# Attention kernel on Trainium2: query stacks in halves, side tasks at an even share, largest hyperbolic scores by transfers

## The chip, the cores and the metric

The kernel runs on one core of a Trainium2 chip. The time is the device time of one execution in microseconds; lower is better. Five engines work side by side and meet at semaphores: PE (matrix products), ACT (functions, exponentials), DVE and POOL (elementwise work and reductions), SP (here it only issues DMAs). PE writes to PSUM, in banks of 512 floats per partition; ACT and DVE read PSUM, POOL does not.

## The reference

```
x: (4, 2048, 256);  16 heads of width 16;  q, k rotated
y = x + layernorm(attention(layernorm(x)))
    heads 0-5   softmax(q k / 4)           causal
    heads 6-9   hyperbolic: scores 1 / (1e-6 + dis),
                dis = sqrt(1/c) arccosh(max(-c (q k - tq tk), 1 + 1e-7)), tq = sqrt(1/c + |q|^2)
    heads 10-15 softmax(4 qn kn), qn and kn of length one
out = y + layernorm(soft_moe(layernorm(y)))    16 experts, 256 slots
```

All is in float32. The three head kinds are reordered into four groups of four heads: STD (plain, 4 heads of the first kind), MIX (two of the first, two of the last kind), COS (four of the last kind) and HYP (the four hyperbolic ones).

## The kernel before

There are three stages: `block_project` (layernorm, products with the weights, rotation; parts of q and k in bfloat16 go to DRAM), `block_attend` (attention, 417 to 2992 us of the profile) and `block_experts` (the rest). The change concerns the second.

**Two streams.** Queries are cut into four tiles of 512 (`qt`), keys into blocks of 128 (`kb`); causal masking leaves 40 units (qt, kb) per group and batch (`UNITS`). The plain groups run in the order COS, MIX, STD: 120 units per batch, each in two half slots of two heads. One half slot is a *slot*: 240 per batch, 960 in all. In each slot PE makes the scores of two heads for the next slot (line 1114), ACT takes the exponential (line 1241), and every second slot PE multiplies with the values (line 1138). Beside it run the hyperbolic units, in pairs: 80 pairs, each stretched over about twelve slots, at fixed places from the slot of its root (`STEPS_AT`): root, then distance (4, 5), logarithm (6, 7), inverse (9, 10), values (14, 15). PE makes the scores and DVE takes them to the tile A (a `take`, lines 1169 and 1448), POOL squares (1308), ACT takes the root (1249), DVE and POOL add it, a half each (1409, 1313), ACT takes a logarithm twice (1256, 1262) and an exponential of the negative (1268), POOL subtracts the largest score M (1323), ACT takes the exponential (1273).

**Side tasks.** A softmax needs a row maximum. For STD, half of MIX and HYP it comes from score products made once more the other way round: a `chunk` is one PE product of 128 queries by up to 512 keys into a side bank (1156) and one DVE reduction (1436); 400 of them per batch (160 HYP, 160 STD, 80 MIX). For the plain groups a `split` cuts the maxima into bfloat16 parts and `rows` writes them into rows 96 to 98 of the query stack. For HYP the least of the arguments goes through a chain of small steps on DVE and ACT (`least_a`, `largest_scores`) to the largest score, per query one number; four `spread` tasks then bring it to all 128 partitions as M: PE multiplies the number, broadcast, with a unit matrix (1185), DVE copies (1459). This is done 16 times, once per batch and query tile. All side products share two PSUM banks (`sbank`): PE waits for DVE to have emptied the bank used two tasks ago, and PE, ACT, DVE and POOL each take their instructions in the order in which they are written.

**The plan.** `side_plan` lays the tasks out over the slots ahead of time. Fixed ones (takes, spreads, untransposes) come first; the chunks follow by due slot, each not before its stacks are loaded (`stack_ready`). A slot takes chunks as long as an estimate of DVE's time stays below 0.87 of an estimate of ACT's time in that slot (`SIDE_SHARE`), and in the first six slots below 3 us (`EARLY_US`).

**The stacks.** Keys and queries lie in SBUF as stacks of 102 rows, loaded from DRAM by nine DMAs for each half of a query stack and six for a key stack. Three query stacks exist: one for HYP, two that the plain groups take in turn. A half is loaded when the scores of the half that lay there are made; SP waits for that in program order, at the slots of `LOAD_Q` and `LOAD_K` (a pair of slots for the two halves). SP goes through the slots in order too; it waits mostly for the untransposed outputs that it stores.

Of the kernel before, what the change touches and what calls it, by code (L numbers as in the profile page):

```python
# [26 lines left out]
P = 128  # L27
# [41 lines left out]
LOAD_Q = {STD_G: (26, THIRD + 2), COS_G: (THIRD + 26, 2 * THIRD + 2), MIX_G: (2 * THIRD + 26, 2), HYP_G: (90, 12)}  # L69
# [5 lines left out]
SIDE_SHARE, EARLY_US, EARLY = 0.87, 3.0, 6  # L75
TAKE_US, ADD_US, CHUNK_US, CHUNK_COL, SPLIT_US, MISC_US = 0.68, 1.5, 0.17, 1.04e-3, 0.3, 0.69
# [41 lines left out]
def stack_ready(b, g, qt):  # L118

    half = qt // 2  # L120
    if b == 0:
        return LOAD_Q[STD_G][half] + 14 if g == STD_G else 0
    keys = (b if g in (MIX_G, STD_G) else b - 1) * BSLOT + LOAD_K[g] + 16
    early = g == HYP_G or (g, half) == (MIX_G, 0)
    queries = (b if not early or (g, half) == (HYP_G, 1) else b - 1) * BSLOT + LOAD_Q[g][half] + 14
    return max(keys, queries)
# [24 lines left out]
def side_plan(passes, where):  # L151
# [11 lines left out]
    for b in range(B):  # L163
        for qt in range(NQT):
            m = (b * NU + UNITS.index((qt, 0))) // 2
            s = where["inverse1", m - 1] + 5 if m else where["inverse0", 0] - 3
            assert s + 1 <= where["inverse0", m]
# [29 lines left out]
    s, left = 0, EARLY_US  # L197
    split_at = {}
    while tiles:
        ready = [t for t in tiles if t[2] <= s]  # L200
        if not ready:
            s += 1
            left = SIDE_SHARE * scalar_time(passes, s) - load[s]
            continue
        tile = min(ready, key=lambda t: t[:2])
        tiles.remove(tile)
        for task in tile[3]:
# [17 lines left out]
BANKED = ("chunk", "rows", "spread", "untranspose", "take")  # L225
# [97 lines left out]
def load_queries(sp, k, d, b, g, at, half, i):  # L323

    _, to, row, rows = Q_ROWS[i]
    t = slice(half * T // 2, (half + 1) * T // 2)
    part = d["parts_h"][b, 0, G * g:G * g + G, :, t]
# [4 lines left out]
    sp.dma_start(k["QS"][at][to:to + rows, :, t], src).then_inc(k["q_loaded"][at][half], 16)  # L332
# [6 lines left out]
def block_project(nc, k, d):  # L339
# [3 lines left out]
    with ctx:  # L343
# [55 lines left out]
        with nc.Block() as block:  # L399
            @block.sync  # L400
            def _(sp):
# [14 lines left out]
                for m in range(NGRP + 2):  # L416
# [21 lines left out]
                    if m >= NT // U + 3:  # L438
                        for g, i in early_k[:1]:
                            load_keys(sp, k, d, 0, g, first_at[g], i)  # L440
                        for g, half, i in early_q[:4]:
                            load_queries(sp, k, d, 0, g, first_at[g], half, i)
# [3 lines left out]
                for g, half, i in early_q:  # L446
                    load_queries(sp, k, d, 0, g, first_at[g], half, i)
# [415 lines left out]
HYP_DVE, HYP_ACT = 5, 5  # L863


def block_attend(nc, k, d):
# [16 lines left out]
    k_at, k_nth, q_at, q_nth, v_at, v_nth = {}, {}, {}, {}, {}, {}  # L883
    place = {HYP_G: 0, COS_G: 1, MIX_G: 2, STD_G: 3}
    for b in range(B):
# [4 lines left out]
        for i, g in enumerate((COS_G, MIX_G, STD_G)):  # L890
            v_at[b, g], v_nth[b, g] = (3 * b + i) % 2, (3 * b + i) // 2 + 1
            q_at[b, g], q_nth[b, g] = 1 + (3 * b + i) % 2, (3 * b + i) // 2 + 1
        v_at[b, HYP_G], v_nth[b, HYP_G] = 2, b + 1
        q_at[b, HYP_G], q_nth[b, HYP_G] = 0, b + 1
# [3 lines left out]
    with ctx:  # L898
# [6 lines left out]
        def sem(name):  # L905
# [14 lines left out]
        mhyp = sb("mhyp", [P, NT, G])  # L920
        hw = sb("hw", [P, 2, NT, G])
# [15 lines left out]
        storing = sem("storing")  # L937
        rz_ready, split_step, least_done, hyp_dve, hyp_act, mask_step = map(
            sem, ["rz_ready", "split_step", "least_done", "hyp_dve", "hyp_act", "mask_step"])
        sq_done, root_done, sum_dve, sum_pool, ln2_done, ln3_done, rec_done, sub_done = map(  # L940
            sem, ["sq_done", "root_done", "sum_dve", "sum_pool", "ln2_done", "ln3_done", "rec_done", "sub_done"])

# [22 lines left out]
        with nc.Block() as block:  # L965
            @block.sync
            def _(sp):
# [5 lines left out]
                def load_q(b, g, half):  # L973

                    for i in range(Q_DMAS):
                        load_queries(sp, places, d, b, g, q_at[b, g], half, i)
# [27 lines left out]

                for i in range(2):
                    sp.sem_inc(y_stored[i], 16)
                assert k_at[0, COS_G] == q_at[0, COS_G] == 1 and k_at[0, HYP_G] == q_at[0, HYP_G] == 0
# [7 lines left out]
                load_q(0, MIX_G, 1)  # L1015
# [7 lines left out]
                def paced_q(at, b, g, half):  # L1023

                    i, rest = divmod(at - LOAD_Q[g][half], PACE["q"])
                    if rest == 0 and 0 <= i < Q_DMAS:
                        load_queries(sp, places, d, b, g, q_at[b, g], half, i)

                for s in range(SLOTS_ALL):
# [15 lines left out]

                    if b < B:
                        for half in range(2):
                            if at == LOAD_Q[STD_G][half]:
                                wait_scores(b, COS_G, half)
                            paced_q(at, b, STD_G, half)  # L1050
                    if b + 1 < B:
# [3 lines left out]
                        if at == LOAD_Q[HYP_G][0]:  # L1055
                            wait_scores(b, HYP_G, 0)
                        paced_q(at, b + 1, HYP_G, 0)
                        for half in range(2):
                            if at == LOAD_Q[COS_G][half]:
                                wait_scores(b, MIX_G, half)  # L1060
                            paced_q(at, b + 1, COS_G, half)
# [3 lines left out]
                        if at == LOAD_Q[MIX_G][0]:  # L1065
                            wait_scores(b, STD_G, 0)
                        paced_q(at, b + 1, MIX_G, 0)
                    if 0 < b < B:
                        if at == LOAD_Q[MIX_G][1]:
                            wait_scores(b - 1, STD_G)  # L1070
                        paced_q(at, b, MIX_G, 1)
                        if at == LOAD_K[MIX_G]:
                            wait_scores(b - 1, STD_G)
                        paced_k(at, b, MIX_G)
                        if at == LOAD_Q[HYP_G][1]:
                            wait_scores(b - 1, HYP_G)
                        paced_q(at, b, HYP_G, 1)
                        if at == LOAD_K[STD_G]:
                            wait_scores(b - 1, HYP_G)
# [1128 lines left out]
```

## Time and profile before

| | us |
|---|---|
| median of 3 runs (lowest, highest) | 3573.96 (3569.93, 3581.12) |
| the profiled execution | 3583.43 |
| its span, first to last instruction | 3581.6 |
| ACT busy in the span | 2818.6 (79%) |
| PE busy | 2740.7 (77%) |
| DVE busy | 2478.4 (69%) |
| POOL busy | 2031.7 (57%) |

Times in the profile are us from the start of the span. The busy share is an average over three stages with different limits, so the stretches are to be read one by one. A wait is put down to what ended it, with its engine and line.

### The profile page before, as it was taken

To read this page: it belongs to the slowest core of one execution; us is meant where nothing else is said; L and a number is where in the kernel's file an instruction comes from. 1 tells how busy PE (TensorE), PEld (TensorE's weight loads), DVE (VectorE), ACT (ScalarE), POOL (GpSimd) and SP (SyncE) were. 2 spreads that over 40 slices of the span, in tenths; PEclk is the share of its full clock that TensorE was granted. 3 is DMA by queue.
4 is the path that set the end of the run, shared out by engine and by line. 5 is a ranking of instruction groups with operands and counts; after the bars stand their busy time and mean duration, and the time that the engine had idled before them with its cause. 6 is when DMAs were issued, how large, how long until landed. Compare 5 with 4: busy or idle time off the path is not lost. (4 is left out here: it accounts for less than half of the span.)

```text
span 3581.6 us, 43770 instructions
## 1 busy us (share of the span) xinstructions
PE 2740.7 (77%) x15484; PEld 1190.2 (33%) x15484; DVE 2478.4 (69%) x4407; ACT 2818.6 (79%) x3164; POOL 2031.7 (57%) x1434
## 2 busy tenths in 40 slices
PE   6777688888867788876788788778888765678776
PEld 3445332222213232221222222122222212567665
DVE  6888678877735878874488777547888733565562
ACT  4566489989998989989999989999998995343441
POOL 4555356766766666666767657676676762120221
PEclk9888789899878998898899898888989977877876
DMA  3355710202005030110403002040000004001100
GB/s 89 115 138 134 174 21 2 52 10 38 13 2 85 4 49 12 29 24 2 75 13 49 12 4 49 2 75 13 19 4 4 5 2 134 24 18 53 47 24 24
DMA packets 140458, 147.01 MB, mean 41 GB/s; under 512 B 49105, under 2 KB 118353, under 8 KB 140241
## 3 DMA queue, kind: packets, MB, share of 16 engines
q1 hardware_dynamic: 140240, 144.22, 18.2%
q8 instruction: 124, 2.03, 0.3%
q14 instruction: 94, 0.76, 0.1%
HBM read 91.76 MB, written 52.43 MB: 40 GB/s over the span
## 5 line engine op out<-in xcount | busy, mean ns | idle before, releaser
L1436 DVE TENSOR_REDUCE b_mxp<-b_side 128x1 f32<-128x512 f32 (+3 forms) x1600 | 900.8, 606 | 240.9 <-PE b_side L1156 117.6
L1308 POOL TENSOR_TENSOR b_EH<-b_A 128x1024 f32<-128x1024 f32 (+3 forms) x320 | 521.1, 1639 | 820.8 <-DVE b_A L1448 820.4
L1241 ACT ACTIVATE b_E<-b_score 128x1024 f32<-128x1024 f32 x960 | 845.5, 897 | 175.3 <-PE b_score L1118 97.5
L1323 POOL TENSOR_TENSOR b_A<-b_A,b_M 128x1024 f32<-128x1024 f32 (+3 forms) x320 | 674.7, 2125 | 13.2 <-ACT b_A L1268 13.1
L1448 DVE TENSOR_SCALAR b_A<-b_side 128x512 f32<-128x512 f32 (+1 forms) x640 | 381.5, 633 | 259.8 <-PE b_side L1169 256.3
L1138 PE MATMUL b_out<-b_E,b_V 128*17 128x512 f32 (+3 forms) x3840 | 525.2, 622 | 1.2 <-ACT b_E L1241 1.2
L1409 DVE TENSOR_TENSOR b_A<-b_A,b_EH 128x1024 f32<-128x1024 f32 (+3 forms) x160 | 339.7, 2160 | 100.2 <-ACT b_EH L1249 100.1
L1156 PE MATMUL b_side<-b_KS,k_QS 102*128 102x512 bf16 (+3 forms) x800 | 288.7, 382 | 139.4 <-DVE b_mxp L1436 108.3
L1313 POOL TENSOR_TENSOR b_A<-b_A,b_EH 128x1024 f32<-128x1024 f32 (+3 forms) x160 | 388.5, 2448 | 7.0 <-ACT b_EH L1249 7.0
L1262 ACT ACTIVATE b_A<-b_A,k_eps_dis,k_root 128x1024 f32<-128x1024 f32 (+1 forms) x320 | 351.8, 1155 | 0.0
L1273 ACT ACTIVATE b_A<-b_A 128x2048 f32<-128x2048 f32 (+3 forms) x160 | 265.0, 1656 | 13.1 <-POOL b_A L1328 7.7
L1256 ACT ACTIVATE b_A<-b_A 128x2048 f32<-128x2048 f32 (+3 forms) x160 | 265.9, 1662 | 8.1 <-POOL b_A L1313 7.7
L1249 ACT ACTIVATE b_EH<-b_EH,k_m_one 128x2048 f32<-128x2048 f32 (+3 forms) x160 | 270.7, 1739 | 1.0
L1268 ACT ACTIVATE b_A<-b_A 128x2048 f32<-128x2048 f32 (+3 forms) x160 | 265.0, 1657 | 0.0
L1114 PE MATMUL b_score<-b_QS,k_KS 102*128 102x512 bf16 (+3 forms) x640 | 196.7, 380 | 76.3 <-ACT b_E L1241 76.0
L1114 PE MATMUL b_score<-k_QS,b_KS 102*128 102x512 bf16 (+3 forms) x640 | 206.6, 401 | 60.0 <-ACT b_E L1241 59.5
L1647 POOL TENSOR_TENSOR c_XN<-c_XN,c_beta 128x256 f32<-128x256 f32 x64 | 57.6, 931 | 340.2 <-DVE c_XN L1728 340.2
L1156 PEld LDWEIGHTS b_side<-b_KS,k_QS 102*128 102x128 bf16 x800 | 77.9, 100 | 396.3 <-DVE b_mxp L1436 281.9
L476 POOL TENSOR_TENSOR a_QK<-a_T 128x256 f32<-128x256 f32 x64 | 83.3, 1301 | 149.5 <-DVE a_T L552 149.5
L1118 PE MATMUL b_score<-k_identb,k_neg_lowb 128*128 128x128 bf16 x768 | 167.4, 237 | 0.0
L1138 PE MATMUL b_out<-b_A,b_V 128*17 128x512 f32 (+3 forms) x1280 | 161.7, 580 | 1.4 <-ACT b_A L1273 1.4
L1156 PE MATMUL b_side<-k_KS,k_QS 102*128 102x512 bf16 (+3 forms) x320 | 119.7, 393 | 52.2 <-DVE b_mxp L1436 39.1
(230 smaller groups left out, 4906.7 us busy)
## 6 DMA issues: line engine op xcount, KB each, us to landing
parts<-a_TS SPq DMA_DIRECT2D x32, 768.0 KB
k_QS<-parts SPq DMA_DIRECT2D x120, 128.0 KB
b_QS<-parts SPq DMA_DIRECT2D x72, 128.0 KB
v_dram<-a_V SPq DMA_DIRECT2D x16, 544.0 KB, 3.0
b_V<-v_dram SPq DMA_DIRECT2D x16, 544.0 KB, 4.7
a_X<-x SPq DMA_DIRECT2D x16, 512.0 KB, 6.6
y_dram<-b_YT SPq DMA_DIRECT2D x64, 128.0 KB, 2.0
c_Y<-y_dram SPq DMA_DIRECT2D x16, 512.0 KB, 6.8
```

Of the source, the lines that this page charges most:

```text
L1114: ins = t.matmul(score[half][:, x, c0:QT], KS[k_at[b, g]][0:KROWS, h, kb * P:(kb + 1) * P], QS[q_at[b, g]][0:KROWS, h, qt * QT + c0:(qt + ...
L1138: ins = t.matmul(obank[hyp][32 * h:32 * h + PW, c0:QT], V[:, v_at[b, g], kb, PW * h:PW * h + PW], probs[:, h, c0:QT], start=(kb == 0), sto ...
L1156: ins = t.matmul(out[:, 0:wide], QS[q_at[b, g]][0:KROWS, h, q:q + P], KS[k_at[b, g]][0:KROWS, h, c * QT:c * QT + wide], start=True, stop=n ...
L1241: a.activation(E[:, n % 2, 2 * half:2 * half + 2, c0:QT], score[half][:, :, c0:QT], ACT.Exp).then_inc(e_ready, 1)
L1249: a.activation(x, x, ACT.Sqrt, bias=k["m_one"][:, :]).then_inc(root_done, 1)
L1262: ins = a.activation(x, x, ACT.Ln, bias=k["eps_dis"][:, :], scale=k["root"][:, h:h + 1])
L1308: g_.tensor_tensor(hyp_tile(EH, n, half), x, x, ALU.mult).then_inc(sq_done, 1)
L1313: g_.tensor_tensor(x, x, hyp_tile(EH, n, 1), ALU.add).then_inc(sum_pool, 1)
L1323: ins = g_.tensor_tensor(x, x, M[:, hh, c0:QT], ALU.subtract)
L1409: v.tensor_tensor(x, x, hyp_tile(EH, n, 0), ALU.add).then_inc(sum_dve, 1)
L1436: v.tensor_reduce(mxp[:, j * G + h, c:c + 1], src[:, 0:wide], AX_X, ALU.min if g == HYP_G else ALU.max).then_inc(side_free, 1)
L1448: v.tensor_scalar(A[:, u // 2 % 2, u % 2, h, c0:QT], src[:, c0:QT], ARG_MIN, None, ALU.max).then_inc(side_free, 1)
```

## The change

- **Query stacks.** The six halves are now six places: three for the plain groups in turn (COS, MIX, STD, half by half) and three for HYP. `query_place` says where a half lies and how often the place has been filled by then. HYP's halves of the next batch are loaded at slots 132 and 146 of a batch (before: 90, and 12 of the next); MIX's at 2 and 26, STD's at 82 and 106 and COS's at 162 and 186.
- **The share.** A slot no longer takes up to 0.87, but the least share that, kept from here on, gets all tasks done three slots before they are due.
- **Largest scores.** The four spreads become one `turn`: PE transposes 16 numbers per partition to 16 rows of 128, DVE copies these to MT, SP stores them to DRAM (8 KB) and, in the next slot's place, loads them back to all 128 partitions as M (1 MB in SBUF). POOL's first subtraction waits for that load, SP for POOL's last subtraction with the old M. The turn stands one slot earlier than the spreads did.
- **1e-6** is added as the bias of ACT's logarithm, not by a DVE instruction.

```
-LOAD_Q = {STD_G: (26, THIRD + 2), COS_G: (THIRD + 26, 2 * THIRD + 2), MIX_G: (2 * THIRD + 26, 2), HYP_G: (90, 12)}
+LOAD_Q = {MIX_G: (2, 26), STD_G: (THIRD + 2, THIRD + 26), HYP_G: (132, 146), COS_G: (2 * THIRD + 2, 2 * THIRD + 26)}
+Q_PLACES = {"plain": ((1, 0), (1, 1), (2, 0)), "hyp": ((0, 0), (0, 1), (2, 1))}
...
+def query_place(b, g, half):
+    if g == HYP_G:
+        n, some = 2 * b + half, Q_PLACES["hyp"]
+    else:
+        n, some = 6 * b + 2 * (COS_G, MIX_G, STD_G).index(g) + half, Q_PLACES["plain"]
+    return some[n % 3], n // 3 + 1
...
-            s = where["inverse1", m - 1] + 5 if m else where["inverse0", 0] - 3
-            for h in range(G):
-                flow[s + h // 2].append(("spread", b, qt, h))
-                load[s + h // 2] += MISC_US
+            s = where["inverse1", m - 1] + 4 if m else where["inverse0", 0] - 3
+            flow[s].append(("turn", b, qt))
+            load[s] += TURN_US
...
+    def share(s, work):
+        most, done = 0.0, 0.0
+        busy, whole, at = 0.0, 0.0, s
+        for due, us in sorted(work):
+            done += us
+            while at <= max(due - SPARE, s):
+                busy, whole, at = busy + load[at], whole + time[at], at + 1
+            most = max(most, (done + busy) / whole)
+        return most
...
-                left += (EARLY_US if s < EARLY else SIDE_SHARE * scalar_time(passes, s)) - load[s]
+                left += share(s, [work_of(tile, i)] + [work_of(t) for t in tiles]) * time[s] - load[s]
...
+                def store_largest(b, qt):
+                    sp.wait_ge(side_free, bank_of["turn", b, qt] + 1 + TWO)
+                    sp.dma_start(d["m_dram"][b * NQT + qt, :, :], MT[:, :]).then_inc(m_stored, 16)
+                def load_largest(b, qt):
+                    n = b * NQT + qt
+                    sp.wait_ge(m_stored, 16 * (n + 1))
+                    if n:
+                        sp.wait_ge(sub_done, 2 * (b * NU + UNITS.index((qt, 0))))
+                    sp.dma_start(M[:, :, :].rearrange("p h t -> p (h t)"), d["m_dram"][n, :, :].rearrange(
+                        "a t -> (a t)").partition_broadcast(P)).then_inc(m_loaded, 16)
...
-                        for j in range(JB):
-                            ins = t.matmul(out[:, j * P:(j + 1) * P],
-                                           mhyp[:, qt * JB + j, h:h + 1].to_broadcast([P, P]), k["ident"][:, :],
-                                           start=True, stop=True)
+                        ins = t.transpose(out[0:G * JB, 0:P],
+                                          mhyp[:, qt * JB:(qt + 1) * JB, :].rearrange("p j h -> p (j h)"),
+                                          k["ident"][:, :])
...
-                        pool.wait_ge(side_free, bank_of["spread", b, qt, G - 1] + 1 + TWO)
+                        pool.wait_ge(m_loaded, 16 * (b * NQT + qt + 1))
...
-                        v.tensor_scalar(w1, w1, 1e-6, None, ALU.add).then_inc(hyp_dve, 1)
...
-                            dve.wait_ge(sub_done, 2 * (b * NU + UNITS.index((qt, 0))))
-                        v.tensor_copy(M[:, h, :], src[:, :]).then_inc(side_free, 1)
+                            dve.wait_ge(m_stored, 16 * (b * NQT + qt))
+                        v.tensor_copy(MT[:, :], src[0:G * JB, 0:P]).then_inc(side_free, 1)
```

## Rows read from the trace of the kernel before

**Rows 1.** The page's 40 slices of the span: busy tenths of DVE and ACT.
```profile
DVE  6888678877735878874488777547888733565562
ACT  4566489989998989989999989999998995343441
```
**Rows 2.** Windows: from:to, length, busy us (x count) PE PEld DVE ACT POOL, PE's clock, DMA share, GB/s.
```profile
417.00:480.00 63.00, 53.03 (x282) 20.49 (x281) 42.38 (x86) 38.85 (x42) 22.02 (x15) 0.74 0.56 103
480.00:978.00 498.00, 409.33 (x2356) 131.75 (x2355) 395.59 (x627) 449.22 (x407) 333.17 (x207) 0.89 0.13 23
978.00:1125.00 147.00, 105.73 (x606) 32.07 (x608) 55.33 (x80) 143.40 (x137) 101.15 (x64) 0.80 0.26 43
1125.00:1629.00 504.00, 409.05 (x2366) 132.38 (x2359) 403.46 (x629) 451.47 (x408) 327.81 (x202) 0.88 0.14 24
1629.00:1776.00 147.00, 100.96 (x612) 31.48 (x610) 56.98 (x81) 141.07 (x137) 97.87 (x62) 0.84 0.24 44
1776.00:2267.00 491.00, 398.87 (x2364) 130.59 (x2363) 398.67 (x632) 451.67 (x408) 331.98 (x204) 0.92 0.14 24
2267.00:2410.00 143.00, 101.96 (x608) 31.55 (x606) 60.86 (x87) 139.75 (x139) 100.05 (x64) 0.81 0.24 44
2410.00:2847.00 437.00, 358.14 (x2086) 116.25 (x2085) 360.14 (x557) 401.78 (x363) 299.50 (x186) 0.91 0.05 10
```
**Rows 3.** Waits, whole span: who waited for whom, us in total, times, longest.
```profile
PEld b_side L1156 <- DVE b_mxp L1436: 539.9, 854, 4.7
...
ACT b_E L1241 <- PE b_score L1118: 97.5, 87, 4.6
...
ACT b_E L1241 <- PE b_score L1114: 75.3, 84, 4.4
```
**Rows 4.** Timeline of 1918 to 1928: start, us, instruction, idle before it and releaser.
```profile
1916.36 5.75 POOL L1313 TENSOR_TENSOR b_A<-b_A,b_EH 128x1024 f32<-128x1024 f32 x2
1918.67 4.53 DVE L1409 TENSOR_TENSOR b_A<-b_A,b_EH 128x1024 f32<-128x1024 f32 x2
...
1923.12 1.27 DVE L1459 COPY b_M<-b_side 128x512 f32<-128x512 f32 x2
...
1926.83 0.38 ACT L1241 ACTIVATE b_E<-b_score 128x256 f32<-128x256 f32 x1 [1.69 <-PE b_score L1118]
```
**Rows 5.** Windows, all engines, from the first valley to the last chunk.
```profile
978.00:2890.00 1912.00, 1503.18 (x8816) 481.79 (x8814) 1355.75 (x2088) 1772.07 (x1624) 1287.88 (x796) 0.89 0.14 25
```
**Rows 6.** Windows of line 1436 alone (DVE busy us and count), two stretches.
```profile
1125.00:1629.00 504.00, 220.33 (x393) 0.88 0.14 24
...
978.00:2890.00 1912.00, 654.18 (x1158) 0.89 0.14 25
```
**Rows 7.** Groups by line and form: count, busy us, mean ns, idle before and releasers.
```profile
L1409 DVE TENSOR_TENSOR b_A<-b_A,b_EH 128x1024 f32<-128x1024 f32 x112 | 261.0, 2363 | 59.6 <-ACT b_EH L1249 59.6
...
L1459 DVE COPY b_M<-b_side 128x512 f32<-128x512 f32 x64 | 43.8, 689 | 56.4 <-PE b_side L1185 56.4
...
L1404 DVE TENSOR_SCALAR b_hw<-b_hw 128x16 f32<-128x16 f32 x16 | 18.6, 1162 | 0.5
```
**Rows 8.** DMA issues by line: count, KB each, median us from issue to landing.
```profile
b_V<-v_dram SPq DMA_DIRECT2D x16, 544.0 KB, 4.7
...
y_dram<-b_YT SPq DMA_DIRECT2D x64, 128.0 KB, 2.0
...
c_X<-x SPq DMA_DIRECT2D x4, 2048.0 KB, 8.5
```
**Rows 9.** Timeline around the first set of M and a later one.
```profile
461.28 0.22 ACT L1233 ACTIVATE b_mhyp<-b_hw 128x16 f32<-128x16 f32 x1
...
471.97 2.36 POOL L1323 TENSOR_TENSOR b_A<-b_A,b_M 128x1024 f32<-128x1024 f32 x1 [0.33 <-ACT b_A L1268]
...
2370.52 0.21 ACT L1233 ACTIVATE b_mhyp<-b_hw 128x16 f32<-128x16 f32 x1
...
2385.09 2.36 POOL L1323 TENSOR_TENSOR b_A<-b_A,b_M 128x1024 f32<-128x1024 f32 x1
```

More of the change, by code:

```diff
@@ L120, in stack_ready @@
     half = qt // 2
-    if b == 0:
-        return LOAD_Q[STD_G][half] + 14 if g == STD_G else 0
+    if b == 0 and (g in (HYP_G, COS_G) or (g, half) == (MIX_G, 0)):
+        return 0
+    queries = (b - 1 if g in AHEAD else b) * BSLOT + LOAD_Q[g][half] + 14
     keys = (b if g in (MIX_G, STD_G) else b - 1) * BSLOT + LOAD_K[g] + 16
-    early = g == HYP_G or (g, half) == (MIX_G, 0)
-    queries = (b if not early or (g, half) == (HYP_G, 1) else b - 1) * BSLOT + LOAD_Q[g][half] + 14
-    return max(keys, queries)
+    return queries if b == 0 else max(keys, queries)
+def query_place(b, g, half):
[4 more added lines that the diff above has]
+    return some[n % 3], n // 3 + 1
 def scalar_time(passes, s):
@@ L196, in side_plan, with work_of @@
                 tiles.append((due, g, stack_ready(b, g, qt), some))
-    s, left = 0, EARLY_US
-    split_at = {}
+    time = [scalar_time(passes, s) for s in flow]
+    def share(s, work):
[7 more added lines that the diff above has]
+        return most
+    def work_of(tile, first=0):
+        return tile[0], sum(task_time(t) for t in tile[3][first:] if t[0] != "rows")
+    s, split_at = 0, {}
+    left = share(0, [work_of(t) for t in tiles]) * time[0] - load[0]
     while tiles:
@@ L202, in side_plan @@
             s += 1
-            left = SIDE_SHARE * scalar_time(passes, s) - load[s]
+            left = share(s, [work_of(t) for t in tiles]) * time[s] - load[s]
             continue
@@ L206, in side_plan @@
         tiles.remove(tile)
-        for task in tile[3]:
+        for i, task in enumerate(tile[3]):
             if task[0] == "rows":
@@ L224 @@
 U = 4
-BANKED = ("chunk", "rows", "spread", "untranspose", "take")
+BANKED = ("chunk", "rows", "turn", "untranspose", "take")
 def build_constants(nc, ctx, d):
@@ L320, in load_keys, with load_queries @@
     sp.dma_start(k["KS"][at][to:to + rows, :, :], src).then_inc(k["k_loaded"][at], 16)
-def load_queries(sp, k, d, b, g, at, half, i):
+def load_queries(sp, k, d, b, g, half, i):
     _, to, row, rows = Q_ROWS[i]
-    t = slice(half * T // 2, (half + 1) * T // 2)
-    part = d["parts_h"][b, 0, G * g:G * g + G, :, t]
+    (at, there), _ = query_place(b, g, half)
+    part = d["parts_h"][b, 0, G * g:G * g + G, :, half * T // 2:(half + 1) * T // 2]
+    t = slice(there * T // 2, (there + 1) * T // 2)
     if rows == HD:
@@ L331, in load_queries @@
         src = part[:, row, :].partition_broadcast(rows)
-    sp.dma_start(k["QS"][at][to:to + rows, :, t], src).then_inc(k["q_loaded"][at][half], 16)
+    sp.dma_start(k["QS"][at][to:to + rows, :, t], src).then_inc(k["q_loaded"][at][there], 16)
 NGRP = B * NT // U
@@ L862 @@
 MSPLIT = 5
[L863 removed]
+HYP_DVE, HYP_ACT = 4, 5
 def block_attend(nc, k, d):
@@ L941, in block_attend, with queries @@
             sem, ["sq_done", "root_done", "sum_dve", "sum_pool", "ln2_done", "ln3_done", "rec_done", "sub_done"])
+        def queries(b, g, qt):
+            (at, there), _ = query_place(b, g, qt // 2)
+            first = there * T // 2 + qt % 2 * QT
+            return QS[at], first
         def hyp_unit(n):
@@ L975, in load_q @@
                     for i in range(Q_DMAS):
-                        load_queries(sp, places, d, b, g, q_at[b, g], half, i)
+                        load_queries(sp, places, d, b, g, half, i)
                 def load_v(b, g):
@@ L1054, in _ @@
                         paced_k(at, b + 1, COS_G)
-                        if at == LOAD_Q[HYP_G][0]:
+                        if at == LOAD_Q[HYP_G][0] and b:
+                            wait_scores(b - 1, HYP_G)
+                        paced_q(at, b + 1, HYP_G, 0)
+                        if at == LOAD_Q[HYP_G][1]:
                             wait_scores(b, HYP_G, 0)
[L1057 to L1061, printed above, removed]
+                        paced_q(at, b + 1, HYP_G, 1)
                         if at == LOAD_K[HYP_G]:
@@ L1083, in _ @@
                             store(task[1])
+                        elif task[0] == "turn":
+                            store_largest(*task[1:])
+                    for task in flow.get(s - 1, []):
+                        if task[0] == "turn":
+                            load_largest(*task[1:])
                 for i in range(2):
```

100 lines of the change are left out of this document (54 added, 46 removed).

## The prediction

> **What bounds the kernel now.** Read the page's slices first: from the sixth to the thirty-third slice, the attention stage, ACT is at 8 or 9 tenths, and DVE is high except in a valley of two slices per batch, the last one at the stage's end [rows 1]. Then cut the stage at the valleys [rows 2]; the cuts are the starts of the exponentials of slots 0, 20, 200, 260, 440, 500, 680, 740 and 900. The first eight stretches show the whole argument. In the full stretches of batches 1 to 3 (504, 491 and 437 us) ACT works 451.5, 451.7 and 401.8 us, so it idles 52.5, 39.3 and 35.2 us: 127.1 us on 1304.9 us of work, 9.7%. In the three valleys (147, 147 and 143 us) it idles 3.6, 5.9 and 3.3 us: 12.8 us on 424.2 us, 3.0%. ACT does the same kind of work in both. What differs is DVE: 1162.3 us of work in the full stretches, 0.891 us per us of ACT's work, against 173.2 us, 0.408, in the valleys. So ACT is the bound, and what it loses, it loses where DVE is crowded.
>
> The list of waits says how [rows 3]. ACT's exponentials wait 97.5 and 75.3 us for scores, and PE, which makes the scores, stands with its side tasks behind DVE (539.9 us before the weight loads of line 1156 alone). PE takes its work in order and has two side banks: if DVE is late, the next scores are late. A timeline of one bad place shows it [rows 4]: DVE's two root additions end at 1923.20, the copies of the spread scores come only then and wait for PE in turn, and the exponential at 1926.83 has idled 1.69 us.
>
> **The even share.** Of 400 row-maximum tasks per batch (one score matmul, one DVE reduction) the planner now puts nearly all into the full stretches, because the second half of the hyperbolic queries arrives only at slot 12 of its own batch. With three hyperbolic half places it is loaded at slot 146 of the batch before, ready at 160; the keys, at 178, decide. Then 160 tasks per batch can go into the valley. In return the STD tasks can start at slot 96, not 40, but by the old plan they ran from about 110 on anyway. From the first valley to the last task there are 654.2 us of reductions (1158) beside 1772.1 us of ACT's work, and DVE works 1355.8 us in all [rows 5, 6]. Without 12 sets of spread copies (48 by 0.689 us, 33 us, [rows 7]) the even load is 1322.7 / 1772.1 = 0.746, between 0.891 and 0.408.
>
> In pairs of hyperbolic units (80 pairs on 951 slots, 11.9 slots each): a full stretch had 393 tasks on 180 slots, 25.9 per pair, the even plan 1158 on 718 slots, 19.1 per pair. The 6.8 tasks fewer, by 0.565 us, take 3.8 us of DVE out of a pair whose ACT idles 127.1 / 43.9 = 2.9 us. Every pair of the valleys gets work in exchange, but on an ACT that now waits 12.8 / 15.2 = 0.84 us there.
>
> What ACT idles at a load of 0.746 no row shows. One end: idle grows in proportion to DVE's load; 0.030 + 0.70 x 0.067 = 0.077 of 1772 us is 137 us, against 139.9 us now, a gain of 3 us. Other end: nothing is lost until DVE is late, and the valleys' 3.0% holds everywhere: 53 us, a gain of 87 us. I take 3.6% (64 us), a **gain of 76 us**, near the second end, because a late DVE costs only what exceeds the slack of two banks, and 3.8 us leaves the pair while 2.9 us is lost. Nothing else steps in: PE and POOL work 1503 and 1288 of these 1912 us [rows 5].
>
> Batch 0 has no valley ahead of it, so its 400 tasks are still due by slot 198. Its stretch (498 us, 48.8 us idle) gains little: 3 us, between 0 and 10. The first 20 slots idle 24.2 us of 63 [rows 2]; before, they took a flat 3 us of tasks per slot for six slots, now what is due: a gain of 4 us, between -6 and 10.
>
> **The largest hyperbolic scores.** 16 sets lose four copies and their waits: DVE copied 43.8 us and idled 56.4 us ahead of the copies [rows 7], 6.3 us a set. Each gains one 16 x 128 copy, under the 0.689 us of one spread copy, and one wait for PE, some 1.3 us together. PE's turn waits for ACT's last small step, as the first spread did, with the next scores queued behind it; DVE queues its side tasks behind the copy as it did behind four. 5 us less on DVE per set reaches ACT only in part; [rows 4] shows 1.69 us in one set. 0.6 us by 16, **10 us** (0 to 25). The addition of 1e-6 goes into ACT's bias at no price (ACT runs the same function); DVE loses 18.6 us of it [rows 7], most of it waiting, and 3 us reaches ACT (0 to 6).
>
> **The transfers.** M now goes out as 8 KB and comes back to 128 partitions, 1 MB. The trace has no such load. By the DMA rows 544 KB land after 4.7 us and 2048 KB after 8.5 us, so 1 MB after 5.9 us; a store lands after 2.0 us [rows 8]. With PE, DVE and issue (1 + 0.7 + 0.8) the path is 10 to 11 us; the earlier kernel has 10.5 us between the last ACT step and the first subtraction in the very first set and 14.4 us in the tightest later one (461.50 to 471.97, 2370.73 to 2385.09) [rows 9]; the other 14 have 16 us and more, and the turn stands one slot earlier than the spread did. SP waits twice more per set, for the turn and for POOL's old subtractions; behind it wait query and key loads, which are due 14 slots (some 36 us) later, and stores. POOL waits for M, ACT's next exponentials for POOL. Cost 4 us (0 to 15): a few us in the first sets, whose loads share the queue with V and keys. The Trainium skill, "DMA: Bandwidth & Descriptors", section "Anatomy of one DMA", gives about 2.0 us fixed plus the bytes over 436 GB/s; that would be 4.4 us for M's load and would leave the cost at nothing. The rows agree on the fixed part (2.0 us) and are slower on the rest (544 KB would take 3.3 us), so the rows' figure stands.
>
> The query loads are as many and as large as before, and each is ready ahead of its first task: nothing, 0 to 10 us lost if SP stands behind M's waits.
>
> **Sum.** 76 + 3 + 4 + 10 + 3 - 4 = 92 us less. The profiled execution took 3583.4 us (its span 3581.6 and 1.8 around it), so 3491; it was 9.5 us over the median of the runs, 3574.0, on whose scale the forecast is **3482 us**.
>
> **Rivals.** (a) Proportion: ACT's idle follows DVE's load, flattening only moves it. For it: within the full stretches nothing shows a threshold. Against: 3.0% at 0.408 is nearly nothing. Gain 3 + 3 + 10 + 3 - 4 = 15 us: 3559.
> (b) A fixed toll per pair. The pair's two root additions wait for ACT's roots and for POOL: 4.53 us for two while POOL adds on the other halves [rows 4]. If any queue of tasks behind them makes the scores late, each pair that gets tasks pays the 2.9 us. The 15.2 valley pairs then rise from 0.84 to 2.9 us, 31 us, the full ones gain nothing, and with 4 us for M the time is 3609. It decides above 139.9 / 60.6 = 2.3 us per pair. Against: 3.8 us of tasks leave each pair. The Trainium skill, "SBUF — State Buffer", section "Who interferes with whom", says that a DVE operation with two SBUF inputs and a GpSimd operation exclude each other for a whole instruction; by that rule these additions stay late whatever the tasks. The trace agrees as far as the additions go: their mean is 2.36 us [rows 7], and these two followed POOL's; the reductions read PSUM, so the rule is not theirs.
> (c) M is late: if the 128 reads of one 8 KB row land in 20 us, not 6, each set stalls POOL by about 7 us on the mean of its slack; 16 by 7 is 112 us, and with the 92 us gained the time is about 3594. It decides where the load passes 18 us.
> (d) The toll nearly vanishes, below the valleys' 3%: 40 us more, 3442.
> That the plan stays uneven would look like (a).
>
> **Chances.** Forecast 0.66 (its own range 3440 to 3530: idle between 6.0% and 2.4% with the small terms at their ends), (a) 0.14, (b) 0.10, (c) 0.05, (d) 0.05. A difference under 0.3%, 11 us, is not told from none. Faster: forecast, (d) and half of (a), 0.78; same: the other half and the edge of (c), 0.09; slower: (b) and most of (c), 0.13. The range 3435 to 3565 leaves out (b), (c) and the tails.
>
> **What would show it.** DVE without valleys from slot 200 on, at 7 tenths; reductions at about 1.6 per slot in all stretches; ACT's waits for scores under 100 us in all, not 173; no line of spread copies; M's load landing 5 to 8 us after its issue, and POOL's first subtractions of a set without a wait for it. Wrong would be: even reductions with ACT's idle share still at 7% or more (a, b), or POOL waiting for M's transfer by more than 3 us a set (c).

## The result: 3438.84 us, 0.962 of before, and the profile after

The changed kernel takes 3438.84 us (median of four, 3437.99 to 3441.52); the kernel before took 3574.97 us (median of four). The ratio is 0.962 [0.9603, 0.9636]. The forecast, 3482 us, had the sign and, for the even share, the mechanism; the gain is 136 us, not 92.

The page of the changed kernel: its span, the busy tenths of two engines in 40 slices, and ACT's exponentials (busy us, mean ns; idle before them and its main releaser).

```profile
span 3439.7 us, 42670 instructions
...
DVE  6988677778876767777677777766777725575562
ACT  4665589999999999999999999999999993342441
...
L1298 ACT ACTIVATE b_E<-b_score 128x1024 f32<-128x1024 f32 x960 | 842.7, 902 | 59.8 <-PE b_score L1175 34.2
```

Against [rows 1] DVE has lost its valleys: it is at 6 and 7 tenths from the twelfth slice to the 32nd. ACT is at 9 in every slice from the seventh to the 33rd, where it had been at 8 and 9.

Windows over the same nine stretches (cuts at the same slots), columns as in [rows 2]:

```profile
415.00:472.00 57.00, 43.98 (x240) 15.04 (x238) 37.78 (x75) 38.34 (x41) 23.09 (x17) 0.81 0.56 117
472.00:941.00 469.00, 386.01 (x2220) 115.04 (x2218) 373.52 (x592) 447.15 (x408) 332.84 (x205) 0.89 0.18 33
941.00:1089.00 148.00, 121.44 (x703) 36.49 (x702) 102.14 (x169) 143.86 (x137) 101.89 (x64) 0.86 0.26 47
1089.00:1549.00 460.00, 365.44 (x2137) 107.84 (x2135) 330.69 (x524) 445.96 (x407) 330.79 (x202) 0.89 0.17 34
1549.00:1694.00 145.00, 116.29 (x708) 35.39 (x709) 101.42 (x170) 141.44 (x138) 98.17 (x62) 0.91 0.26 48
1694.00:2154.00 460.00, 369.28 (x2136) 109.00 (x2134) 347.07 (x526) 448.61 (x409) 335.36 (x204) 0.88 0.17 34
2154.00:2297.00 143.00, 119.71 (x704) 36.25 (x705) 103.46 (x169) 139.44 (x139) 98.90 (x64) 0.86 0.23 47
2297.00:2702.00 405.00, 323.56 (x1899) 96.73 (x1896) 300.65 (x465) 398.40 (x363) 301.81 (x186) 0.89 0.09 20
2702.00:2843.00 141.00, 103.13 (x580) 26.16 (x583) 59.71 (x82) 138.69 (x126) 93.07 (x56) 0.81 0.01 3
```

Length less ACT's busy time is ACT's idle time. In batches 1 to 3 (third to eighth row) it is 4.1, 14.0, 3.6, 11.4, 3.6 and 6.6: 43.3 us, against 139.9 in the same slots of [rows 2], so 96.6 us less. Batch 0 (second row) has 21.9 against 48.8, the first 20 slots 18.7 against 24.2. The eight stretches together are 143 us shorter (2430 to 2287), of which ACT's idle time is 129 and its busy time 14; the span is 141.9 us shorter.

The waits, whole span (who waited for whom, us in total, times, longest):

```profile
PEld b_side L1213 <- DVE b_mxp L1491: 483.7, 740, 4.3
...
DVE b_mxp L1491 <- PE b_side L1213: 239.2, 273, 3.8
...
ACT b_E L1298 <- PE b_score L1175: 34.2, 30, 3.5
ACT b_E L1298 <- PE b_score L1172: 22.9, 30, 3.0
...
POOL b_A L1380 <- ACT b_A L1325: 15.9, 11, 11.2
```

ACT's waits for scores fall from 173 us [rows 3] to 57. PE's weight loads still stand behind DVE for 484 us, against 539.9, so most of these waits reach ACT in neither kernel. POOL's subtraction of M (line 1380) waits for ACT and never for the transfer.

### The profile page after: what moved, and what is told of

Read it like the earlier page. It is cut to its first block and busy times, and to the rows that moved or that the text cites. A ratio compares the mean times of both kernels' runs of the same rounds, so it can differ in the third digit from the quotient of the medians.

```text
span 3439.7 us, 42670 instructions
## 1 busy us (share of the span) xinstructions
PE 2660.2 (77%) x14988; PEld 1119.6 (33%) x14988; DVE 2417.3 (70%) x4343; ACT 2805.4 (82%) x3164; POOL 2041.5 (59%) x1434
## 5 line engine op out<-in xcount | busy, mean ns | idle before, releaser
L1464 DVE TENSOR_TENSOR b_A<-b_A,b_EH 128x1024 f32<-128x1024 f32 (+3 forms) x160 | 341.3, 2170 | 21.9 <-ACT b_EH L1306 21.8
L1172 PE MATMUL b_score<-k_QS,k_KS 102*128 102x512 bf16 (+3 forms) x800 | 249.5, 387 | 95.0 <-ACT b_E L1298 83.6
L1313 ACT ACTIVATE b_A<-b_A 128x2048 f32<-128x2048 f32 (+3 forms) x160 | 266.2, 1664 | 11.6 <-POOL b_A L1370 11.4
L1213 PE MATMUL b_side<-b_KS,b_QS 102*128 102x512 bf16 (+3 forms) x568 | 204.3, 385 | 78.0 <-DVE b_mxp L1491 52.8
L1213 PE MATMUL b_side<-b_KS,k_QS 102*128 102x512 bf16 (+2 forms) x472 | 170.0, 390 | 57.1 <-DVE b_mxp L1491 46.0
L1172 PE MATMUL b_score<-b_QS,b_KS 102*128 102x512 bf16 (+1 forms) x480 | 155.4, 400 | 63.8 <-ACT b_E L1298 63.3
L1213 PE MATMUL b_side<-k_KS,k_QS 102*128 102x512 bf16 (+3 forms) x424 | 153.9, 389 | 65.0 <-DVE b_mxp L1491 51.5
L1172 PE MATMUL b_score<-k_QS,b_KS 102*128 102x512 bf16 (+1 forms) x480 | 147.8, 382 | 41.6 <-ACT b_E L1298 41.0
```

What stands on the lines that cost most here:

```text
L1172: ins = t.matmul(score[half][:, x, c0:QT], KS[k_at[b, g]][0:KROWS, h, kb * P:(kb + 1) * P], stack[0:KROWS, h, q + c0:q + QT], start=True, ...
L1213: ins = t.matmul(out[:, 0:wide], stack[0:KROWS, h, q + j * P:q + (j + 1) * P], KS[k_at[b, g]][0:KROWS, h, c * QT:c * QT + wide], start=Tru ...
L1464: v.tensor_tensor(x, x, hyp_tile(EH, n, 0), ALU.add).then_inc(sum_dve, 1)
```

## Experiments

All ratios are to the kernel before, run on the same chip; one point of ratio is 36 us.

**The three parts, each undone in the changed kernel, and the turn alone.** The parts are the stacks (six half places), the share (least even share in place of 0.87 and 3 us) and the turn (one transpose and two transfers in place of four spreads). The fourth change, 1e-6 as ACT's bias, has no run of its own. It goes with the stacks: the kernels with old stacks (the kernel before, turn_alone, old_stacks, share_alone) all add it by the DVE instruction, those with new stacks by the bias, so "stacks" means both below. In turn_alone this differs from its expectation, which names the bias.

turn_alone: the kernel before, with the turn and its transfers.
```
...
-            for h in range(G):
-                flow[s + h // 2].append(("spread", b, qt, h))
-                load[s + h // 2] += MISC_US
+            flow[s].append(("turn", b, qt))
+            load[s] += TURN_US
...
```


> The kernel before with the turn and the two transfers in place of the four spreads, and 1e-6 as ACT's bias; stacks and share as before. Lateness theory (ACT loses only what DVE's side tasks are late beyond the slack of two banks): the full stretches keep 0.87 us of DVE work per us of ACT's, so 10 to 20 us faster than before (3555 to 3565), idle of batch 0's stretch still over 38 us. Spreads theory (the sets of four copies and their waits caused most of the stalls, since each blocked DVE for about 6 us): 60 to 100 us faster (3475 to 3515), batch 0's idle near the 22 us of the changed kernel.

spreads_back: the changed kernel with the four spreads again, no transfers of M.
```
...
-            flow[s].append(("turn", b, qt))
-            load[s] += TURN_US
+            for h in range(G):
+                flow[s + h // 2].append(("spread", b, qt, h))
+                load[s + h // 2] += MISC_US
...
```


> The changed kernel with the four spreads again, no transfers of M; new stacks, least share. Lateness theory: 10 to 25 us slower than the changed kernel (3449 to 3464), since DVE has room at the even share. Spreads theory: 60 to 100 us slower (3500 to 3540). If the transfers of M cost something that the profile does not show: faster than the changed kernel.

old_stacks: the changed kernel with the old stacks and load slots, and the DVE addition of 1e-6.
```
-LOAD_Q = {MIX_G: (2, 26), STD_G: (THIRD + 2, THIRD + 26), HYP_G: (132, 146), COS_G: (2 * THIRD + 2, 2 * THIRD + 26)}
+LOAD_Q = {STD_G: (26, THIRD + 2), COS_G: (THIRD + 26, 2 * THIRD + 2), MIX_G: (2 * THIRD + 26, 2), HYP_G: (90, 12)}
...
```


> The changed kernel with the query stacks, loads and their slots as before; least share and turn as changed. The plan then has 39 to 45 row-maximum tasks per 20 slots in the full stretches (47 before, 34 after) and two empty groups of 20 per batch. Lateness theory: idle share of those stretches between the two, well under the line between them, 3455 to 3485 us. Proportion theory (idle follows DVE's load wherever it is put): no slower than the changed kernel, 3439 to 3445.

old_deal: the changed kernel with the old share.
```
-            left = share(s, [work_of(t) for t in tiles]) * time[s] - load[s]
+            left = SIDE_SHARE * time[s] - load[s]
...
```


> The changed kernel with the old deal (0.87 of ACT's time per slot, 3 us in the first six); new stacks and turn as changed. The plan then puts 40 to 60 tasks per 20 slots wherever stacks are ready and 3 to 24 in between. Lateness theory: stalls come back in the dense groups, some 60 to 100 us slower than the changed kernel (3500 to 3540). Proportion theory: within 10 us of the changed kernel, as DVE's total work is the same.

Measured: turn_alone 1.0011 [0.9996, 1.0025]; spreads_back 0.975 [0.9732, 0.9769]; old_stacks 0.9766 [0.9733, 0.9799]; old_deal 0.9885 [0.9854, 0.9917]. So in the changed kernel the share is worth 2.65 points (95 us), the stacks 1.5 (52 us), and the turn 1.3 (46 us), while the turn alone is worth nothing. Three of these lie outside the ranges that the expectations gave to the theory of the prediction (lateness): turn_alone gains nothing, not 10 to 20 us; spreads_back loses 46 us, between the 10 to 25 of lateness and the 60 to 100 of spreads; old_stacks loses 52, not 16 to 46. Windows of turn_alone, batches 0, then 1 to 3:

```profile
480.00:976.00 496.00, 398.67 (x2277) 120.65 (x2277) 396.41 (x621) 449.17 (x408) 330.47 (x204) 0.89 0.15 29
...
1123.00:1630.00 507.00, 410.50 (x2288) 120.86 (x2285) 399.79 (x628) 451.67 (x408) 327.15 (x203) 0.87 0.15 30
1773.00:2270.00 497.00, 406.69 (x2283) 121.28 (x2283) 403.46 (x630) 451.55 (x408) 332.11 (x204) 0.88 0.15 30
2412.00:2861.00 449.00, 358.56 (x2015) 108.20 (x2019) 356.46 (x554) 401.94 (x363) 296.49 (x189) 0.87 0.07 17
```

DVE's work is that of [rows 2] (399.8 and 403.5 us in the full stretches against 403.5 and 398.7): a deal that fills each slot to 0.87 puts row-maximum tasks wherever room comes free. That this is why the turn is worth nothing here is not shown: under the same deal, but with the new stacks, it is worth 0.8 points (29 us, stacks_alone against old_deal below).

In spreads_back the full stretches of batch 0 and batch 1, and the waits:

```profile
472.00:964.00 492.00, 402.79 (x2330) 127.39 (x2328) 391.22 (x604) 448.12 (x408) 333.05 (x207) 0.89 0.15 25
1111.00:1580.00 469.00, 375.12 (x2224) 121.87 (x2218) 342.17 (x529) 448.10 (x409) 332.59 (x203) 0.89 0.16 26
```
```profile
DVE b_M L1511 <- PE b_side L1238: 76.2, 59, 5.3
ACT b_E L1294 <- PE b_score L1171: 62.4, 66, 3.1
...
ACT b_E L1294 <- PE b_score L1168: 43.7, 51, 3.0
```

Batch 0's stretch idles 43.9 us, twice the 21.9 of the changed kernel; batch 1's 20.9 against 14.0. Waits for scores are 106 us against 57. Of the 46 us about half lies in batch 0, where the plan is crowded and where [rows 2] had made me expect little.

In old_deal two windows, a valley and the stretch behind it:

```profile
978.00:1132.00 154.00, 123.41 (x700) 36.20 (x699) 107.59 (x176) 144.43 (x137) 100.21 (x63) 0.87 0.25 45
1132.00:1620.00 488.00, 377.68 (x2157) 110.82 (x2156) 335.08 (x522) 448.41 (x407) 327.33 (x202) 0.86 0.17 32
```

DVE works 335.1 us per 448.4 of ACT's, 0.747, the load that the changed kernel has there (0.742), yet ACT idles 39.6 us, not 14.0. (The profiled execution is the slowest of its four, 13 us over their median, and the granted clock of this stretch is 0.86, not 0.89.) The tasks stand unevenly inside the stretch: by the starts of DVE's reductions in the trace, 5 to 58 in each 20 slots, where the changed kernel has 25 to 45. A mean load says little unless it is even.

**What makes the scores late: DVE's time, PE's time, or M's path.** Each is added to the changed kernel by itself. dose8 and dose2 give DVE a reduction that nobody reads, every eighth or second slot:
```
+                    if s < NSLOT and s % 2 == 0:
+                        v.tensor_reduce(dosed[:, s // 2 % 16, :], k["zero"][:, :].unsqueeze(1).to_broadcast([P, JB, P]), AX_X, ALU.max)
```


> The changed kernel with one more DVE reduction (128 x 512 of a constant, its result unused, some 0.6 us) at the head of every eighth slot: 22.5 of them, 13 us, on the 180 slots of a full stretch, about what the spreads put on DVE there. Load theory (the spreads hurt through DVE's time alone, which batch 0's stretch has least room for): batch 0's stretch from 22 to about 40 us of idle, the whole 35 to 50 us slower than the changed kernel (3475 to 3490 where the kernel before takes 3575). Waits theory (the spreads hurt because PE and DVE stand waiting for ACT's last step and for each other): the dose waits for nobody, batch 0's stretch stays under 30 us, the whole 5 to 20 us slower (3445 to 3460).

> The changed kernel with the same unused DVE reduction at the head of every second slot: 54 us on the 180 slots of a full stretch, so DVE's load of the even stretches goes from 0.75 to about 0.87 us per us of ACT's work, and PE's work stays. If DVE's time makes the scores late: idle near the 9 to 10% that the full stretches of the kernel before had at 0.89, and more in batch 0, together 140 to 180 us slower than the changed kernel (3580 to 3620). If it was PE's share of the row-maximum tasks: at most 40 us slower (under 3480).

triple_load: M is loaded three times, one load after the other, and POOL waits for the third.
```
+                    sp.wait_ge(m_loaded, 48 * n + 16)
+                    sp.dma_start(M[:, :, :]...).then_inc(m_loaded, 16)
+                    sp.wait_ge(m_loaded, 48 * n + 32)
+                    sp.dma_start(M[:, :, :]...).then_inc(m_loaded, 16)
```


> The changed kernel with M's load made three times, one after the other, and POOL waiting for the third: M is there some 10 to 11 us later per set. In the profile of the changed kernel M lands 2.8 to 13.0 us before its first subtraction (median about 9). Hidden-transfer theory: POOL waits in about half of the 16 sets, 30 to 40 us in total, of which less than half reaches ACT: 0 to 15 us slower (3439 to 3454). Late-M theory (POOL's slack ahead of ACT is used up, each us counts): 35 to 100 us slower.

add_236: the planner's estimate of a root addition at its measured mean [rows 7].
```
-ADD_US = 1.5
+ADD_US = 2.36
```


> The changed kernel with the planner's price of a root addition on DVE set to the measured 2.36 us instead of 1.5, so that it deals fewer tasks beside the additions and more elsewhere. If lateness right behind the additions is what is left of ACT's idle: 5 to 20 us faster than the changed kernel (3420 to 3435). If the remaining idle has other places: within 5 us of it.

Measured: dose8 0.9637 [0.9623, 0.9652], dose2 0.9742 [0.9728, 0.9757] (1.2 points, 44 us), triple_load 0.9641 [0.9626, 0.9655], add_236 0.9606 [0.959, 0.9622]. In dose2, the added reductions (min, median and max ns) and the full stretches:

```profile
L1540 DVE TENSOR_REDUCE b_dosed<-k_zero x480: 628/676/689, 414.5 to 2878.4; 128x4 f32<-128x512 f32 x160
```
```profile
473.00:960.00 487.00, 390.73 (x2230) 114.26 (x2227) 423.55 (x681) 447.90 (x408) 330.59 (x205) 0.88 0.17 32
1115.00:1582.00 467.00, 371.72 (x2148) 109.32 (x2141) 383.76 (x616) 447.62 (x408) 331.30 (x202) 0.88 0.17 33
1729.00:2195.00 466.00, 374.76 (x2137) 110.43 (x2136) 395.69 (x616) 449.55 (x409) 335.38 (x204) 0.86 0.17 33
2340.00:2753.00 413.00, 331.79 (x1902) 96.76 (x1900) 344.94 (x545) 399.11 (x363) 301.44 (x185) 0.87 0.08 20
```

The last three carry 0.86 to 0.88 of DVE per us of ACT, a little under the load of the full stretches before (0.891), and ACT idles 19.4, 16.5 and 13.9 us, 3.8%, not 9.7%. The 44 us lie just over the 40 that the expectation put as the most if DVE's time was not the cause, and far from 140 to 180. dose8, in batch 0, brings DVE to the load that spreads_back has there (0.869 and 0.873):

```profile
474.00:949.00 475.00, 386.82 (x2225) 114.69 (x2217) 388.49 (x613) 447.24 (x407) 331.16 (x205) 0.89 0.17 33
```

ACT idles 27.8 us, not 43.9. So DVE's load alone isn't what the kernel before lost by. old_stacks has the turn and the least share as well and about dose2's load in batch 1 (0.848; dose2 has 0.857), but made of row maxima, at the same granted clock:

```profile
1093.00:1576.00 483.00, 390.90 (x2231) 114.90 (x2230) 380.56 (x590) 448.55 (x408) 328.68 (x203) 0.88 0.16 31
```

ACT idles 34.5 us there, 19.4 in dose2. The same load made of row maxima costs more. Each of these is a PE product and a bank as well; which of the two makes the difference this pair doesn't show. The prediction's "DVE is late" was only part of it.

For triple_load the wait that the changed kernel does not have, and the DMAs (KB each, median us to landing):

```profile
POOL b_A L1386 <- DMA b_M<-m_dram: 28.4, 8, 6.9
```
```profile
b_M<-m_dram SPq DMA_DIRECT2D x48, 1024.0 KB, 4.7
```

Two more loads in a row, over 9 us a set, bring POOL 8 waits of 28.4 us in all and the time 0.2 points, with intervals that overlap: the single load is hidden with room to spare. add_236 is not told from the changed kernel.

**The spreads' place and PE's part; the share and the stacks alone.**

spreads_late: spreads_back with the spreads two slots later, the chain of small steps left where it was.
```
-            s = where["inverse1", m - 1] + 5 if m else where["inverse0", 0] - 3
+            s = where["inverse1", m - 1] + 7 if m else where["inverse0", 0] - 3
...
+            chain[b, qt] = s - chain_steps(b, qt)[-1] - 2 * (m > 0)
...
```


> The changed kernel with the four spreads, two slots later than they were (and the chain of small steps ahead of them where it was), so that ACT's last step and POOL's old subtractions are done when PE and DVE come to the spreads; DVE's and PE's work is that of the kernel with the spreads back (0.975 of the time before). Waits theory (standing in order behind ACT's step is what the spreads cost): most of the 46 us between that kernel and the changed one comes back, 0.964 to 0.968. Load theory: 0.973 to 0.977. The unused reductions of the same load cost 6 us, so the first is likelier.

pe_dose: the changed kernel with the product of every second row-maximum task made twice.
```
+                        if n % 2 == 0:
+                            t.matmul(out[:, 0:wide], stack[0:KROWS, h, q + j * P:q + (j + 1) * P],
+                                     KS[k_at[b, g]][0:KROWS, h, c * QT:c * QT + wide], start=True, stop=True)
```


> The changed kernel with the product of every second row-maximum task (those of the even side bank) made twice; DVE's work stays, PE gets some 4 us more per pair of hyperbolic units, as much as the unused reductions of every second slot gave to DVE (44 us slower). Chain theory (a side task holds a bank from its product to its reduction, and what makes scores late is the round trip through two banks and PE's own time ahead of the next scores): 40 to 110 us slower than the changed kernel (0.973 to 0.993). DVE theory (only DVE's time counts, PE has 20% idle): under 15 us slower (under 0.967).

share_alone: the kernel before with the least even share.
```
-            left = SIDE_SHARE * scalar_time(passes, s) - load[s]
+            left = share(s, [work_of(t) for t in tiles]) * time[s] - load[s]
...
```


> The kernel before with the least share alone: old stacks, four spreads. If the parts add up, 0.990 (old stacks with the turn took 0.977, and the turn was worth 0.013 at the new stacks). If the turn's worth depends on the room that DVE has, a little less is lost at 39 to 45 tasks per 20 slots: 0.978 to 0.988.

stacks_alone: the kernel before with the six half places and their load slots, and with 1e-6 as ACT's bias.
```
-LOAD_Q = {STD_G: (26, THIRD + 2), COS_G: (THIRD + 26, 2 * THIRD + 2), MIX_G: (2 * THIRD + 26, 2), HYP_G: (90, 12)}
+LOAD_Q = {MIX_G: (2, 26), STD_G: (THIRD + 2, THIRD + 26), HYP_G: (132, 146), COS_G: (2 * THIRD + 2, 2 * THIRD + 26)}
...
```


> The kernel before with the new stacks alone: old deal, four spreads. If the parts add up, 1.001 (0.9885 with the turn, and the turn worth 0.013). If a deal that fills each slot to 0.87 gives the turn's room to other tasks, the turn was worth nothing here either: 0.985 to 0.992.

Measured: spreads_late 0.978 [0.9766, 0.9795], pe_dose 0.9683 [0.9669, 0.9697], share_alone 0.9788 [0.9772, 0.9804], stacks_alone 0.9967 [0.9954, 0.998], which lies between its two expectations and in neither.

spreads_late fells my reading of the spreads as a wait for ACT's last small step. Moved away from it, PE's wait for that step (5.1 us in spreads_back) is gone, DVE's copies wait only 42.6 us for PE, not 76.2, and ACT still waits 111 us for scores. What each spread costs on PE stands in windows of its line alone (PE and PEld busy), first the kernel before, then the turn in the changed kernel:

```profile
417.00:2990.00 2573.00, 79.32 (x512) 72.63 (x512) 0.88 0.14 25
```
```profile
415.00:2843.00 2428.00, 5.44 (x16) 1.70 (x16) 0.88 0.17 34
```

The spreads hold PE 79.3 us, 5.0 us a set, the turn 5.4 us in all. So the turn takes 74 us off PE beside 39 us off DVE.

pe_dose (802 more products) shows that PE's side work counts too: 0.63 points, 22 us. Its full stretches of batches 0 and 1:

```profile
476.00:955.00 479.00, 397.73 (x2401) 124.18 (x2399) 375.96 (x591) 446.34 (x406) 329.52 (x205) 0.95 0.16 32
1106.00:1568.00 462.00, 376.89 (x2296) 117.27 (x2295) 336.17 (x523) 447.45 (x408) 330.05 (x202) 0.93 0.17 33
```

Batch 0 idles 32.7 us, not 21.9, at nearly the same DVE load (0.842 and 0.835). The whole lies between what the two theories expected: PE's and DVE's time each cost something, neither much. dose8 added 81 us of DVE (120 reductions at 0.676) for 6 us (its interval overlaps that of the changed kernel), and pe_dose 303 us of PE (802 products) for 22. At these rates, an estimate, the turn's 39 us of DVE and 74 us of PE would be worth 3 and 5 us: most of its 46 us is in neither dose. The doses are spread evenly, while a set of four spreads, each with its copy, comes in two slots.

The eight combinations (ratio; with the old share, then with the least share):

| stacks | turn | old share | least share |
|---|---|---|---|
| old | no | 1 | 0.9788 |
| old | yes | 1.0011 | 0.9766 |
| new | no | 0.9967 | 0.975 |
| new | yes | 0.9885 | 0.962 |

Alone the parts give 0.3, 2.1 and -0.1 points, 2.3 together; combined they give 3.8. With the least share the stacks are worth 0.4 points where the spreads stay, 1.5 beside the turn, and the turn 0.2 at old stacks (not told from nothing), 1.3 at new ones. With the old share the stacks are worth 0.3 and 1.3, the turn -0.1 and 0.8. So the share brings 2.1 to 2.7 points whatever else is there, while the stacks and the turn need each other under either deal. Why they do is not shown. The granted clock is a rival that no run separates: as means of all runs, it goes with the turn from 0.858 to 0.844 (old stacks, old share), from 0.866 to 0.851 (old, least), from 0.853 to 0.850 (new, old) and stays at 0.86 (new, least), so it falls where the turn is worth nothing and hardly where it is worth something. The 1e-6, which goes with the stacks, is another. No run is told from the changed kernel as faster.

## Why the forecast had the sign and not the size

From the 92 us of the forecast to the 142 of the span: batches 1 to 3 gave 96.6 us where the even share, the largest scores, 1e-6 and the transfers made 85; batch 0 gave 27 for 3, startup 5.5 for 4, and ACT's own work 14 for nothing. The time lies 1 us under the forecast's own range (3440 to 3530). That it is also that of rival (d), 3442, is luck: (d)'s condition, an idle share under 3%, holds with 2.5%, but its 40 us would leave 24 us of idle time in batches 1 to 3, and 43 are there. The gap is closed by batch 0 and by ACT's own work, in which (d) had no part.

**The even share: right.** Reductions stand at 1.5 to 1.7 per slot in all stretches of batches 1 to 3, as foreseen, and the idle share there is 43.3 of 1717.7 us, 2.5%, a little below the end at which nothing is lost (3.0%) and far from the proportional one (7.7%). Rival (a) is refuted by the changed kernel itself, and rival (b) by the valleys: pairs there now carry tasks and idle 3.6 to 4.1 us per valley, no more than before. The root additions take as long as ever (mean 2.43 us for 128x1024, 2.36 in [rows 7]). The exclusion that the Trainium skill states in "SBUF — State Buffer", section "Who interferes with whom", is consistent with these rows. These long additions did not keep the idle share from falling to 2.5%, and add_236, which deals fewer tasks beside them, gains nothing clear of noise. With the spreads kept, spreads_back idles 70.4 us in the slots of batches 1 to 3, which is 69.5 less than before; the term said 76, with the spreads' copies gone.

**The largest scores: the step that failed.** "0.6 us by 16, 10 us (0 to 25)" measured 46 us at the even share (spreads_back against the changed kernel). What failed is the step from "5 us less on DVE per set" to 0.6 us at ACT: it was scaled from a single late exponential [rows 4], and of what the spreads occupy it counted only DVE's copies and waits. PE takes the scores in the same order, and 79.3 us of spread products were in the trace, unpriced. Pricing both engines would not have been enough: by the rates of dose8 and pe_dose they come to some 8 us of the 46. And the term depends on the other parts: -0.1 points in the kernel before, 0.2 with the share, 0.8 with the stacks, 1.3 with both.

**Batch 0: mis-sized by the same term.** 3 us were forecast, 27 measured. Its stretch in share_alone, then in old_stacks:

```profile
471.00:960.00 489.00, 401.02 (x2326) 127.08 (x2328) 390.51 (x607) 447.74 (x407) 331.40 (x207) 0.90 0.14 23
```
```profile
474.00:945.00 471.00, 383.76 (x2222) 114.04 (x2221) 376.07 (x593) 446.29 (x407) 329.21 (x205) 0.89 0.16 31
```

share_alone leaves 41.3 us of idle time there and spreads_back 43.9; old_stacks, with share and turn, has 24.7, the changed kernel 21.9. So 17 to 22 us of it come from the turn, in the stretch that has no valley to give its tasks to.

**The transfers: nothing that the profile shows, not 4 us.** One set of the changed kernel, from the store to the subtraction (start, us, instruction; SPq issues DMAs):

```profile
453.38 0.28 DVE L1515 COPY b_MT<-b_side 16x128 f32<-16x128 f32 x1
453.68 0.32 SPq L1042 DMA_DIRECT2D m_dram<-b_MT  x1
...
455.09 0.34 SPq L1050 DMA_DIRECT2D b_M<-m_dram  x1
...
462.77 2.35 POOL L1380 TENSOR_TENSOR b_A<-b_A,b_M 128x1024 f32<-128x1024 f32 x1 [0.26 <-ACT b_A L1325]
```

and the DMAs (KB each, median us to landing):

```profile
b_M<-m_dram SPq DMA_DIRECT2D x16, 1024.0 KB, 5.2
...
m_dram<-b_MT SPq DMA_DIRECT2D x16, 8.0 KB, 1.4
```

The 1 MB load lands in 4.3 to 7.8 us, 5.2 at the median, where 5.9 was read from [rows 8]; this first set is the tightest, and M lies ready 2.8 us before POOL's subtraction starts (up to 13.0 in others). Rival (c) is refuted. By the rule of the Trainium skill, "DMA: Bandwidth & Descriptors", section "Anatomy of one DMA", which the page fits to DMAs that GpSimd issues (SP issues these), the load would take 4.4 us, an estimate; the measured 5.2 lies between that and the 5.9. The prediction read a fixed part of 2.0 us from stores of 128 KB; the 8 KB store landed in 1.4.

**ACT's busy time: 14 us less, in no term.** The groups by form (busy us, mean ns, idle before) show part of how. Before, then after:

```profile
L1241 ACT ACTIVATE b_E<-b_score 128x1024 f32<-128x1024 f32 x672 | 677.9, 1026 | 105.6 <-PE b_score L1114 75.3 <-PE b_score L1118 28.7
```
```profile
L1298 ACT ACTIVATE b_E<-b_score 128x1024 f32<-128x1024 f32 x672 | 676.3, 1031 | 33.0 <-PE b_score L1172 22.9 <-PE b_score L1175 8.6
```

One exponential got longer (1031 ns, not 1026), yet the group is busy for less: 672 by the mean exceeds the busy time by 16.5 us, where it was 11.6. The records of instructions that follow each other without a gap overlap, so removing a stall gives back a little more than the gap it showed. Over all of ACT's instructions the durations add up to 3071.8 us before and 3082.6 after, while the busy time falls from 2818.6 to 2805.4: the overlap grows from 253 to 277 us, which covers the 14.

**What stays open.** Where most of the spreads' 46 us comes from. dose8, pe_dose and spreads_late leave only a small part of it to DVE's time by itself, to PE's time by itself and to ACT's last step. What is left, four bank round trips in a row with the scores behind them, is argued; no run adds round trips without work. Why the turn and the stacks need each other is open as well.

## What to carry to other kernels

When an in-order engine serves both the bound's inputs and side work, look at a side task on every engine and buffer it passes through, not only on the one that looks crowded, and in the crowded stretch. Busy time added evenly on one engine cost little here (6 us for 81 on DVE, 22 us for 303 on PE), yet the spreads, with 39 us on DVE and 74 on PE, cost 46. Dealt evenly, side work at 0.742 of the bound's time cost 3.1% of it in one stretch (14.0 of 446.0 us); dealt unevenly, 0.747 cost 8.8% (39.6 of 448.4). And what a part is worth depends on the others: the turn gave nothing, 0.2, 0.8 or 1.3 points in four kernels. A null result of one part alone, as in turn_alone, says little about the whole.

## What the runs showed of the hardware

An 8 KB row of DRAM read by 128 partitions (1 MB) landed in 5.2 us, and an 8 KB store in 1.4 us, under the 2.0 us of 128 KB stores. The records of ACT's back-to-back instructions overlap, as shown above. DVE's 128x1024 root additions took from 1.21 to 3.46 us beside POOL's in the changed kernel. With more products pe_dose had a higher granted TensorE clock in batch 0's full stretch (means of the stretch, 0.95 against 0.89), and PE's busy time there rose only from 386.0 to 397.7 us, though the 182 added products hold PE for 67.7 us by their own line.
